# Expert outputs of a routed FFN: one accumulated DRAM tensor, or eight zeroed planes summed in SBUF

## The diff under test

`ffn_sum` goes. Eight DRAM planes of 2 MB take the expert outputs, two experts to a plane; SyncE fills them with zeros from SBUF ahead of the expert stage. The first writer of a plane writes plainly (`bypass`), the second accumulates after the first has landed. Rows of a plane are permuted (`places`), so that a partition's tokens lie together. Seven planes are loaded in four pieces each, from six experts after their second writer, and DVE adds each piece to `hsum`, which starts as the shared expert's output; the last plane is added by TensorE in PSUM, and the last norm reads PSUM. Gathers run four experts ahead (two before), with four buffers for gathered rows and for outputs. The last norm takes five groups of 4 or 8 tiles in place of eight of 4, and the loops over experts are unrolled.

```diff
-    acc = nc.dram_tensor("ffn_sum", [TOK, D], F32, kind="Internal").ap()
+    SHARES = ((0, 1), (2, 3), (4, 5), (6, 7), (8, 9), (10, 11), (12, 14), (13, 15))
+    NPL = len(SHARES)
+    planes = [nc.dram_tensor(f"ffn_plane{m}", [TOK, D], F32, kind="Internal").ap() for m in range(NPL)]
...
+        planes_v = [a.rearrange("(q t) d -> q t d", q=P) for a in planes]
...
+        LAST = ((0, 4), (4, 12), (12, 20), (20, 28), (28, 32))
+        LAST_LOADS = ((0, 4), (4, 12), (12, 20), (20, 32))
...
+            def zero(m, lo, hi):
+
+                rows = planes[m].rearrange("(q r) d -> q (r d)", q=P).rearrange("q (b n) -> q b n", n=1024)
+                sp.dma_start(rows[:, lo:hi, :], zeros.unsqueeze(1).to_broadcast([P, hi - lo, 1024])).then_inc(zeroed, 16)
...
-            with sp.Fori(0, NG // 2) as h:
-                for k in range(2):
-                    g = 2 * h + k
-                    sp.wait_ge(sh_out_copied, g + 1)
-                    sp.dma_start(acc_v[:, ds(4 * g, 4), :], sout[:, k, :, :]).then_inc(sh_stored[k], 16)
...
+            sp.wait_ge(zeros_set, 1)
+            for m in range(NPL):
+                for b in range(2):
+                    zero(m, 2 * b, 2 * b + 2)
+
+            def load_plane(m):
+
+                n, k = closing(m), m % 2
+                sp.wait_ge(scattered[n % OB], 16 * NS * (n // OB + 1))
+                need(sp, plane_added, 4 * (m - 1))
+                for seg in range(4):
+                    t = slice(8 * seg, 8 * seg + 8)
+                    sp.dma_start(arrived[k][:, t, :], planes_v[m][:, t, :]).then_inc(plane_loaded[k][seg], 16)
...
+                for m in range(NPL - 1):
+                    if e == closing(m) + 6:
+                        load_plane(m)
+            for m in range(NPL - 1):
+                if closing(m) + 6 > E:
+                    load_plane(m)
+
+            sp.wait_ge(scattered[(E - 1) % OB], 16 * NS * (E // OB))
+            sp.wait_ge(plane_added, 4 * (NPL - 2))
+            for i, (lo, hi) in enumerate(LAST_LOADS):
+                sp.dma_start(arrived[(NPL - 1) % 2][:, lo:hi, :], planes_v[NPL - 1][:, lo:hi, :]).then_inc(sum_loaded[i], 16)
...
-                for g in range(2):
-                    pool.wait_ge(sh_stored[g], 16 * (NG // 2))
-                tail = isinstance(n, int) and n == E - 1
-                if not tail:
-                    pool.wait_ge(eo_scaled, 2 * (n + 1))
-
-                if k == 0:
-                    need(pool, scattered[1], 16 * NS * pair)
-                else:
-                    pool.wait_ge(scattered[0], 16 * NS * (pair + 1))
...
+            def scatter(n):
+                k = n % OB
+
+                if n == 0:
+                    pool.wait_ge(zeroed, 32 * NPL)
+                if n % PLACES == 0:
+                    pool.wait_ge(places_ready, n // PLACES + 1)
+                if not opens(n):
+                    w = written_before(n)
+                    pool.wait_ge(scattered[w % OB], 16 * NS * (w // OB + 1))
+                if n < E - 1:
+                    pool.wait_ge(eo_scaled, n + 1)
                 pool.sem_inc(pool_waited, 1)
                 for t in range(NS):
...
-                        out=acc[:, :], out_offset=bass.IndirectOffsetOnAxis(ap=idx_out[:, k4, t:t + 1], axis=0),
-                        in_=eo[:, k, t, :], in_offset=None, compute_op=ALU.add).then_inc(scattered[k], 16)
...
+                        out=planes[plane_of(n)][:, :],
+                        out_offset=bass.IndirectOffsetOnAxis(ap=place[:, n, t:t + 1], axis=0),
+                        in_=eo[:, k, t, :], in_offset=None,
+                        compute_op=ALU.bypass if opens(n) else ALU.add).then_inc(scattered[k], 16)
...
+            for n in range(AHEAD):
+                gather(n)
+            for n in range(E):
+                if n + AHEAD < E:
+                    gather(n + AHEAD)
+                scatter(n)
...
+            pe.wait_ge(eo_scaled, E - 1)
+            pe.wait_ge(tail_scaled, NS)
+            def sum_before(b):
+                if b % 2 == 0:
+                    pe.wait_ge(plane_added, 4 * (NPL - 2) + b // 2 + 1)
+                nc.tensor.matmul(bank[b][:, :], ident[:, :], hsum[:, 4 * b:4 * b + 4, :], start=True, stop=False)
+
+            for b in range(4):
+                sum_before(b)
+            for i, (lo, hi) in enumerate(LAST_LOADS):
+                pe.wait_ge(sum_loaded[i], 16)
+                for b in range(lo // 4, hi // 4):
+                    nc.tensor.matmul(bank[b][:, :], ident[:, :], arrived[(NPL - 1) % 2][:, 4 * b:4 * b + 4, :],
+                                     start=False, stop=True).then_inc(summed, 1)
+                    if b + 4 < 8:
+                        sum_before(b + 4)
...
+            def add_plane(m, seg):
+
+                t = slice(8 * seg, 8 * seg + 8)
+                dve.wait_ge(plane_loaded[m % 2][seg], 16 * (m // 2 + 1))
+                if m >= 1:
+                    dve.wait_ge(plane_added, 4 * (m - 1) + seg + 1)
+                nc.vector.tensor_tensor(hsum[:, t, :], hsum[:, t, :], arrived[m % 2][:, t, :],
+                                        ALU.add).then_inc(plane_added, 1)
...
+            ADD_AFTER = 6
+            ADDS = {}
+            for m in range(NPL - 1):
+                if closing(m) + ADD_AFTER <= E:
+                    for seg in range(4):
+                        ADDS.setdefault(closing(m) + ADD_AFTER + seg // 2, []).append((m, seg))
+            dve.wait_ge(zeroed, 32 * NPL)
```

More of the change, by code:

```diff
@@ L75, in build, with plane_of, opens, written_before @@
     W_UP = 64.0
+    XB, OB, AHEAD = 4, 4, 4
     assert D == P and CAP == 512 and E * 8 == P and NCH * E == 512 and NG * 2 == DIGITS + 1
     table = nc.dram_tensor("token_table", [TOK, ROW], F32, kind="Internal").ap()
-    acc = nc.dram_tensor("ffn_sum", [TOK, D], F32, kind="Internal").ap()
+    SHARES = ((0, 1), (2, 3), (4, 5), (6, 7), (8, 9), (10, 11), (12, 14), (13, 15))
+    NPL = len(SHARES)
+    planes = [nc.dram_tensor(f"ffn_plane{m}", [TOK, D], F32, kind="Internal").ap() for m in range(NPL)]
+    def plane_of(n):
+        return [m for m in range(NPL) if n in SHARES[m]][0]
+    def opens(n):
+        return n == SHARES[plane_of(n)][0]
+    def written_before(n):
+        share = SHARES[plane_of(n)]
+        return share[share.index(n) - 1]
+    def closing(m):
+        return SHARES[m][-1]
     with ExitStack() as ctx:
@@ L164, in build @@
         rstd2 = sb("rstd2", [P, 2, 4])
+        fin_stat = sb("fin_stat", [P, NT, 6])
+        fin_sums = sb("fin_sums", [P, NT, 2])
+        fin_gap = sb("fin_gap", [P, NT])
+        fin_gap2 = sb("fin_gap2", [P, NT])
+        fin_within = sb("fin_within", [P, NT])
+        fin_veps = sb("fin_veps", [P, NT])
+        fin_rstd = sb("fin_rstd", [P, NT])
+        fin_less = sb("fin_less", [P, NT])
         xr = sb("xr", [P, 2, 2, D])
@@ L295, in build @@
         sh_out_copied = sem("sh_out_copied")
-        sh_stored = [sem(f"sh_stored{i}") for i in range(2)]
+        zeros_set = sem("zeros_set")
+        zeroed = sem("zeroed")
+        plane_loaded = [[sem(f"plane_loaded{i}_{seg}") for seg in range(4)] for i in range(2)]
+        plane_added = sem("plane_added")
+        place_step = sem("place_step")
+        places_ready = sem("places_ready")
+        summed = sem("summed")
         rank_dve = sem("rank_dve")
@@ L306, in build @@
         idx_step = sem("idx_step")
-        gathered = [sem(f"gathered{i}") for i in range(2)]
+        gathered = [sem(f"gathered{i}") for i in range(XB)]
         xg_turned = sem("xg_turned")
@@ L319, in build @@
         eo_scaled = sem("eo_scaled")
-        scattered = [sem(f"scattered{i}") for i in range(2)]
+        scattered = [sem(f"scattered{i}") for i in range(OB)]
         sum_loaded = [sem(f"sum_loaded{i}") for i in range(4)]
@@ L329, in build @@
         stored = sem("stored")
-        PER_MAX, PER_IDX = 2, 4
+        PER_MAX, PER_IDX = 2, 3
+        PLACES = 4
         FIRST, PER = 12, 3
@@ L408, in load_down @@
[L408 to L419, removed]
@@ new lines, in _ @@
+            for e in range(2, E + 1):
+                if e < E:
+                    sp.wait_ge(gu_hi_ready, e - 1)
+                    sp.wait_ge(gu_lo_ready, e - 1)
+                    sp.dma_start(w_gu[:, e % 2, :], w_experts[e, :, 0:GU]).then_inc(gu_loaded[e % 2], 16)
+                if e > 2:
+                    sp.wait_ge(eo_done, e - 2)
+                    sp.dma_start(w_down[:, (e - 1) % 2, :], w_experts[e - 1, :, GU:]).then_inc(down_loaded[(e - 1) % 2], 16)
+                for m in range(NPL - 1):
+                    if e == closing(m) + 6:
+                        load_plane(m)
@@ new lines, in _ @@
+            for m in range(NPL - 1):
[5 more added lines that the diff above has]
+                sp.dma_start(arrived[(NPL - 1) % 2][:, lo:hi, :], planes_v[NPL - 1][:, lo:hi, :]).then_inc(sum_loaded[i], 16)
+            for g in range(NG):
+                on_dve = sum(p < 2 * g + 2 for p in ON_DVE)
```

(231 more changed lines are left out.)

243 lines of the change are left out of this document (75 added, 168 removed).

## The computation

```python
scores = softmax(flat_x @ gate_w.T, axis=-1).T
topk_weight, topk_idx = top_k(scores, C)            # 16 experts, C = 512 of 4096 tokens
xg = flat_x[topk_idx]
h = gelu(einsum('ecd,eid->eci', xg, Wg)) * einsum('ecd,eid->eci', xg, Wu)
eo = einsum('eci,edi->ecd', h, Wd) * topk_weight[..., None]
flat_out = zeros_like(flat_x).at[topk_idx.reshape(-1)].add(eo.reshape(-1, d))
out = flat_out + (gelu(hidden @ Sg.T) * (hidden @ Su.T)) @ Sd.T
x = x + layernorm(out)
```

## The kernel as it stood

| what | before |
|---|---|
| time, median of 3 runs | 415.78 us (414.14 to 418.2) |
| the profiled execution: time, span in the profile | 416.24 us, 414.5 us |
| busy share: TensorE, DVE, ScalarE, GpSimd | 75%, 54%, 41%, 66% |
| mean granted TensorE clock | 0.864 |
| DMA traffic | 37.90 MB, mean 91 GB/s; the best of 40 slices 237 GB/s |

### Its profile

One profiled execution on the slowest core, in us unless ns is written; L12 is line 12 of the kernel. 1 busy time (PEld: TensorE's weight loads), 2 busy tenths in 40 slices (PEclk: granted clock), 3 DMA queues, 4 the chain that ended last, 5 costly groups with the idle time before them and its releaser, 6 DMA issues. The chain is left out here.

```text
span 414.5 us, 6810 instructions
## 1 busy us (share of the span) xinstructions
PE 309.4 (75%) x1811; PEld 216.2 (52%) x1811; DVE 224.4 (54%) x759; ACT 169.5 (41%) x416; POOL 272.6 (66%) x315
## 2 busy tenths in 40 slices
PE   3979899994789995579999689796887967960000
PEld 1967688883436563436776356374554635640000
DVE  3854476665776667446776255273563634330194
ACT  2743576673337774144443123241232412210075
POOL 3436687788133443475788887888788878666384
PEclk9998899996589999589999789699996989895555
DMA  8500033323321111055555535545444533232474
GB/s 237 202 27 26 26 104 104 101 90 102 65 25 50 29 51 51 21 144 154 123 117 117 125 74 91 117 117 123 95 97 88 116 70 71 27 31 26 93 205 127
DMA packets 50347, 37.90 MB, mean 91 GB/s; under 512 B 12112, under 2 KB 44880, under 8 KB 50320
## 3 DMA queue, kind: packets, MB, share of 16 engines
q1 hardware_dynamic: 38688, 27.79, 22.2%
q0 software_dynamic: 11264, 8.92, 15.3%
q10 hardware_dynamic: 368, 0.86, 0.6%
HBM read 22.62 MB, written 10.75 MB: 81 GB/s over the span
## 5 line engine op out<-in xcount | busy, mean ns | idle before, releaser
L602 POOL DMA_INDIRECT ffn_sum<-eo,idx_out x64 | 100.9, 1576 | 26.3 <-issue 18.3
L580 POOL DMA_INDIRECT xg<-token_table,idx_in x64 | 67.7, 1057 | 29.2 <-issue 17.4
L1099 ACT ACTIVATE gelu<-bank 128x512 f32<-128x512 f32 x64 | 38.2, 597 | 90.1 <-PE bank L892 85.5
L1485 DVE TENSOR_TENSOR hid<-gelu,bank 128x512 f32<-128x512 f32 x64 | 43.9, 687 | 36.4 <-PE bank L892 35.5
L917 PEld LDWEIGHTS bank<-w_down,hid 128*128 128x128 f32 x512 | 58.9, 192 | 4.3 <-issue 3.3
L917 PE MATMUL bank<-w_down,hid 128*128 128x128 f32 x512 | 60.0, 275 | 0.9 <-issue 0.9
L890 PE MATMUL bank<-xgT_hi,w_gu_hi 128*128 128x512 f16 x128 | 54.0, 422 | 1.5 <-DVE xgT_lo L1450 1.5
L891 PE MATMUL bank<-xgT_lo,w_gu_hi 128*128 128x512 f16 x128 | 54.0, 422 | 0.0
L892 PE MATMUL bank<-xgT_hi,w_gu_lo 128*128 128x512 f16 x128 | 53.1, 415 | 0.0
L564 POOL TENSOR_TENSOR shid<-sgelu,sup 128x512 f32<-128x512 f32 x16 | 21.0, 1314 | 37.2 <-ACT sup L1068 37.2
L884 PE MATMUL bank<-ident,xg 128*128 128x128 f32 x64 | 11.6, 310 | 27.4 <-DMA xg<-token_table,idx_in 27.4
(11 more groups left out here) (236 smaller groups left out, 638.5 us busy)
## 6 DMA issues: line engine op xcount, KB each, us to landing
w_gu<-in_w_experts SPq DMA_DIRECT2D x16, 512.0 KB, 4.5
w_down<-in_w_experts SPq DMA_DIRECT2D x16, 256.0 KB, 2.8
x_sb<-in_x SPq DMA_DIRECT2D x8, 256.0 KB, 4.8
xT_now<-xT SPq DMA_DIRECT2D x16, 128.0 KB, 2.0
token_table<-xr SPq DMA_DIRECT2D x16, 128.0 KB, 1.9
xT<-xrT SPq DMA_DIRECT2D x16, 128.0 KB, 2.0
ffn_sum<-sout SPq DMA_DIRECT2D x8, 256.0 KB, 2.3
xT<-ffn_sum SPq DMA_DIRECT2D x8, 256.0 KB, 4.2
```

What stands on the lines that cost most here:

```text
L580: nc.gpsimd.indirect_dma_start(out=xg[:, k, t, :], out_offset=None, in_=table[:, :], in_offset=bass.IndirectOffsetOnAxis(ap=idx_in[:, k4, ...
L602: nc.gpsimd.indirect_dma_start(out=acc[:, :], out_offset=bass.IndirectOffsetOnAxis(ap=idx_out[:, k4, t:t + 1], axis=0), in_=eo[:, k, t, :] ...
L1099: nc.scalar.activation(gelu[:, c % 2, :], bank[2 + c % 2][:, :], ACT.Gelu, scale=1.0 / W_UP).then_inc(gelu_done, 1)
L1485: nc.vector.tensor_tensor(hid[:, kk % 2, c, :], gelu[:, c % 2, :], bank[4 + c % 2][:, :], ALU.mult).then_inc(hid_done, 1)
```

## Expected

GpSimd's indirect DMA issue was taken to bound the expert stage: 170.8 + 180.5 + 9 = 360, then 3.4 landing and about 25 us gave a span of 389, near 391 as a time; with 2 for zeroing, 393 us, range 382 to 409.

## Timing with the edit

Faster: a run takes 2.9% less time than it did.

| what | after |
|---|---|
| time, median of 4 runs | 403.44 us (402.23 to 404.67) |
| ratio to the kernel before | 0.9714, 95% interval 0.9677 to 0.975 |
| span in the profile | 401.3 us |
| busy share: TensorE, DVE, ScalarE, GpSimd | 78%, 63%, 42%, 66% |
| mean granted TensorE clock | 0.900 |

The kernel is 12 to 13 us faster. A run more than 1.5% above the fastest of its kernel counts as slow and is left out of every median and ratio here; that took out one run of four in the first experiment, and no other. First the page's groups and, from the views of single lines, their spread (ns min/median/max, first and last start), which answer to the earlier trace rows.

What follows compares the result with a forecast made beforehand.

Steps and rivals of the forecast that it cites:

- GpSimd bounds the expert stage; plain writes cost what gathers cost.: Expert stage: GpSimd sets the pace; half the scatters become plain writes priced like gathers, taking off 32 x 0.6 = 19 us.
- Some 17 us before were waits, mostly drains: Expert stage: of 216.5 us some 17 were waits, mostly 3.3 us drains between the last scatters, which leave the path.
- 9 us for slower issues and a busier start: Expert stage: 9 us added because something stretches GpSimd's issue, as slowed gathers showed, and for a busier start.
- 3.4 us for the last scatter's landing: End of the expert stage: the last scatter lands 3.4 us after being issued at 360.
- The last stage stays at 25 us: Last stage, load to stored output: about 25 us as before; DVE work shrinks, sixteen f32 matmuls replace it, ScalarE needs 13 us.
- the prediction had feared 0.50: Last stage: the sixteen f32 matmuls on TensorE would run at a granted clock of 0.50.
- Zeroing takes 55 to 70 us and may hold the first expert; 2 us added.: Shared-expert stage: zeroing 16.8 MB takes 55 to 70 us and can end late enough to hold the first expert; 2 us added.
- the main term: Expert stage: plain writes in place of half the accumulating scatters take 19 us off GpSimd's issue.

Runs made afterwards that it cites:

- the first experiment: All 64 scatters accumulate, none writes plainly, all else as in the changed kernel; 422.40 us, ratio 1.0155 to the kernel before.

## Looking back

### Why the prediction was right, and too hopeful by 10 us

The main cause of the gain is that half the scatters write plainly. GpSimd's issue of 128 indirect DMAs sets the end of the expert stage; a plain write costs it 0.97 us, an accumulating one 1.56, and 32 times the difference is 18.9 us. With all scatters accumulating and all else as changed, the kernel took 422.40 us, 19 us above the changed kernel and 1.6% (0.8 to 2.3) above the kernel before. So the planes earn their place first of all by letting 32 writes be plain.

Step by step:

- *GpSimd bounds the expert stage; plain writes cost what gathers cost.* Right. From the first gather at 167.7 to the last issue ending at 367.1 it waited 1.9 us in the profile after. The trace before had plain gathers only; that the write would cost the same was a guess, and it held.
- *Some 17 us before were waits, mostly drains, and the drains leave the path because a plane's other writer has mostly long landed.* Half wrong. Waits were 9.8 us, 6.8 of them drains; the other 7.3 us were issues above their base price. The change removed 7.9 us of waits. With each expert's scatters waiting for those before it again, the time was 411.90 us, 8.5 us more, the waits lying between the last four experts. The reason given holds for the last four experts alone, where a plane is shared by every second one. Of the first twelve, the other writer of a plane is the expert just before, and the 5 us of gathers between two experts cover its landing. One such wait is left, 1.2 us at 255 us.
- *9 us for slower issues and a busier start.* This is the term that failed first: issues above base price came to 17.0 us and waits to 1.9, 18.9 in all. Some 7 us of the 17.0 the kernel before had too; the new 9.7 come from DVE's plane additions. With the 20 additions of the loop shrunk to four elements, gathers and scatters were busy 149.4 us in place of 159.4 and the time was 397.46 us; with the loads of those planes left out and the additions kept they were busy 161.1 us and the time was 405.25 us. So it is DVE's work and not the loading of these planes (without it the traffic was 56.81 MB in place of 67.29). With the small additions 7.0 us above base price stayed, and no run took those away. The Trainium skill (SBUF — State Buffer, "Who interferes with whom") says that a DVE instruction with two SBUF inputs contends with a GpSimd instruction that reads SBUF. The traces agree with that much: scatters went from 1.55 us to 1.94 to 1.97 while such additions ran; no run separated the port from other ways in which the two engines may disturb each other.
- *3.4 us for the last scatter's landing.* This was read from the start of its issue (385.71 to 389.15) and added to the end of it, where the trace before leaves 1.9 us; so 1.5 us stood in the sum twice. After the change the landing came 2.8 us after the issue's end. That hid a little of the other errors.
- *The last stage stays at 25 us, as DVE's work shrinks and sixteen TensorE sums replace it.* Wrong by 6.1 us: 25.4 before, 31.4 after. DVE's work did not shrink: 16.5 us from 370 to 402 us, against 15.6 in the old last stage. The first statistics come 4.3 us after the first load in place of 3.0, as a TensorE sum lies between; from them to the last store's issue it takes 22.9 us in place of 19.2; and the span ends 4.2 us after that issue in place of 3.1. The slow middle is not TensorE: its sums come every 1.72 us per four tiles. Its granted clock was 1.00 (2.4 GHz) from 370 to 380 us, after the eight matmuls for the planes before had kept it busy for 5.2 us from 365.8 on; the prediction had feared 0.50. In the middle DVE waits for GpSimd's power before it makes the next variance. From the first group's variance to the last one's it takes 16.9 us (375.57 to 392.45) in place of 13.4 (393.59 to 407.02), 3.5 of the 3.7 us: the three groups of eight tiles take 12.4 us in place of 11.4 for as many tiles, and the last group, of four, 4.5 in place of 2.0, as the power and the shift of the eight before it still lie ahead of its variance. In groups of four tiles a turn, from one variance to the next, took 2.9 us, and with the shift moved behind the variance 2.55, where the kernel before took 2.0; the times, 404.56 and 403.82 us, are not distinguishable from the changed kernel's 403.44. So neither change repaired the stage, and which of its parts would is not shown: DVE's five small operations for each variance, its waits for GpSimd and ScalarE, or its operations stretched by GpSimd's additions.
- *Zeroing takes 55 to 70 us and may hold the first expert; 2 us added.* It did not. The 16.8 MB went between 112 and 158 us, in a stretch in which DMA moved 371 GB/s, and were done before the expert stage. The estimate took the best slice of the old page, 237 GB/s, for a ceiling; it was only the most that the old kernel had moved.

In sum: a predicted span of 389 against 401.3 is 6 us from the last stage and 6 to 7 us from the last issue, which ended at 367.1 and not at 360 although the first gather started 3 us sooner. The direction and the main term were right, two terms of the sum were too small. How close the time came is partly luck: the early start (3 us), the landing read too long (0.6) and the 2 us for zeroing took 5.6 us off the error.

### What to carry to other kernels

Where GpSimd's indirect DMAs bound a stage, count them and price them by kind: writing plainly into a zeroed buffer of its own is worth 0.6 us per 128 rows against accumulating, and costs extra loads, additions and zeros on engines that have room. Then look at what those engines do to GpSimd: an addition on DVE that is far off the critical path still took half a microsecond of it each time. When a final stage is rebuilt, compare the turn of its loop, from one group's variance to the next, and not the sum of the engines' busy times.

### What the runs showed of the hardware

Three things I had not expected. Accumulating scatters also make more packets: the software queue had 11264 packets with 64 accumulating scatters, before and in the variant where all accumulate, and 7680 with 32, at the same 8.92 MB; the difference is 112 packets per scatter of 128 rows. Packets under 2 KB fell by 4096, from 37200 where all accumulate to 33104, which is 128 for each of 32 scatters; so a plain write of 128 rows went as 16 larger packets, an accumulating one as 128. The Trainium skill (DMA: Bandwidth & Descriptors, "SWDGE vs HWDGE vs iDMA") says that for GpSimd's DMAs a core computes the descriptors in software, which fits an issue that is longer where there are more packets; no run shows the link itself.

```profile
q0 software_dynamic: 11264, 8.92, 15.3%
...
q0 software_dynamic: 7680, 8.92, 11.0%
```

The first line is of the kernel before, the second of the changed one.

Second, writes of zeros from SBUF to DRAM in pieces of 4 KB reached 400 to 405 GB/s in three of the 40 slices, at a DMA share of 0.99 for the stretch:

```profile
112.00:158.00 46.00, 43.97 (x200) 26.71 (x201) 31.75 (x123) 31.95 (x73) 19.06 (x15) 0.99 0.99 371
```

Meanwhile the search and the shared expert ran on: TensorE was busy 43.97 us of these 46 in both kernels. Third, GpSimd's power took 1.05 us for 4 elements per partition and 1.65 us for 8, so a group of twice the size is not free there.
